# Turning split q and k into stacks with transposing DMAs instead of TensorE, with a new stage order and written-out middle rounds

## The chip, the cores and the metric

The kernel runs on one core of one Trainium2 chip. The metric is the device time of one execution in microseconds; the time before is the median of three runs. A profile is one further execution under the hardware profiler.

## The reference, cut to what matters

The input is x of 4 sequences of 1024 tokens with 128 features. A first block adds an attention block (16 heads of 8 features, normalised q and k, a bias by relative position, causal) with its own MLP; a second one is a mixture of 8 experts (top 2) and one shared expert. A layer norm closes each.

```
xn = rms_norm(x, ln1);  q, k, v = xn @ Wq, xn @ Wk, xn @ Wv        # 16 heads x 8
q, k = q * rsqrt(sum(q*q) + eps), k * rsqrt(sum(k*k) + eps)         # per head
attn = softmax(where(key before query, (q @ k.T + bias) * scale, -1e6))
y = (attn @ v) @ Wo + x;  z = rms_norm(y, ln2)
x = layernorm(x + relu(z @ W1) @ W2 + y)
gates = top 2 of softmax(x @ Wr)
x = layernorm(x + SCALE * (shared(x) + sum over the 2 experts of gate * expert(x)))
```

## The kernel before

A batch is one sequence of 1024 tokens, 8 tiles of 128. Its work has three parts. Part A squares and normalises x, transposes it, projects it to q, k and v, and normalises and splits q and k. Part B is the attention. Part C is everything behind it up to the routing: output projection, MLP, layer norm, choice of experts and the scatter of the rows to DRAM. There are rounds -1 to 4: round v does part A of batch v+1, part B of batch v and part C of batch v-1, as far as these exist. Round -1 is A alone, round 0 is A and B, rounds 1 and 2 are all three, round 3 is B and C, round 4 is C alone, with the shared expert beside it. Then come the experts and the last layer norm. On TensorE, ScalarE, VectorE and GpSimd rounds 1 and 2 are one loop body (Fori).

A round has 48 blocks. Heads go in groups of four; each group has two chunks of 512 queries, and a block is one tile of 128 keys of one chunk (12 blocks a group). For a block TensorE computes the scores of the four heads (L570) into four PSUM banks in turn, VectorE adds the bias near the diagonal (L1230, L1235), ScalarE takes exponentials (L860), and one block later TensorE multiplies them with v (L587). The list STAGES says behind which block each step of A and C stands; every engine walks the same list and does its own share of each step, in this order, so a step that waits holds up all that follows it on its engine.

Scores are exact to float32 although their operands are bf16: each of q and k is cut into three bf16 parts (steps "split", five for each half of the tokens, L1144 to L1172, VectorE), laid out as 64 slots for each token and head, in k_tok and q_tok, tokens on partitions. The semaphore qk_split counts the halves. Scores need the slots on partitions. This turning is the step "stack": for each of k and q and each of 8 pairs of heads TensorE makes eight 128x128 bf16 transposes against an identity (L629) into PSUM bank A, and VectorE copies k's (L1182), ScalarE q's (L824) to k_t and q_t. The first four of the 16 stacks of a batch stand at the end of the round before it, blocks 43 to 45, the other twelve ("carry_stack") in blocks 0 to 24 of its own round. Bank A also takes the steps x_t (transposed x), qkv and v_mean. Scores of a group wait until its stacks are copied (L564); the splits of the next batch wait until the last stack of this one has left k_tok and q_tok (L1158).

In round -1 TensorE also runs the set-up of the bias (L545 to L556), at stage 7, before that stage's own steps. SyncE loads inputs, then the bias, then waits for the last stack and the last bias addition (L481, L482) before it loads the expert weights over the same memory; it does nothing else during the rounds.

The scatter of part C (L1017) is 16 indirect DMAs of GpSimd behind the choice of experts (step "place", L1339); the step "stored" waits for them before the next round's GpSimd steps.

Of the kernel before, what the change touches and what calls it, by code (L numbers as in the profile page):

```python
# [7 lines left out]
ALU = mybir.AluOpType  # L8
# [59 lines left out]
TINY = 1e-30  # L68
RD_COUNT = [sum(2 if m % QCHUNKS == 0 else 1 for m in range(n + 1)) for n in range(NCHUNK)]
# [10 lines left out]
def later(b):  # L80
# [13 lines left out]
    (0, "x_square", 0), (0, "carry_stack", 4),  # L94
    (2, "carry_stack", 5),
    (3, "o_t", 0), (3, "carry_stack", 6), (3, "x_var", 0), (3, "x_norm", 0), (3, "o_t", 1),
    (4, "y", 0), (4, "carry_stack", 7),
    (5, "y", 1), (5, "y_square", 0),
    (6, "carry_v", 3), (6, "x_t", 0),
    (7, "x_t", 1), (7, "y_var", 0),  # L100
    (8, "qkv", 0),
    (9, "qkv", 1), (9, "y_norm", 0),
    (10, "qkv", 2), (10, "y_t", 0),
    (11, "qkv", 3), (11, "y_t", 1),
    (12, "h", 0), (12, "qkv", 4),
    (13, "qk_square", 0), (13, "qk_ss", 0), (13, "qkv", 5),
    (14, "qkv", 6), (14, "h", 1),
    (15, "carry_stack", 8), (15, "qk_rs", 0),
    (16, "qk_rs", 1), (16, "h", 2), (16, "qk_rs", 2), (16, "qkv", 7),
    (17, "carry_stack", 9), (17, "h", 3), (17, "qk_n", 0),  # L110
    (18, "carry_stack", 10), (18, "z", 0),
    (19, "qk_square", 1), (19, "carry_stack", 11), (19, "z", 1), (19, "qk_ss", 1),
    (20, "qk_rs", 3), (20, "carry_stack", 12), (20, "z", 2),
    (21, "z", 3), (21, "carry_stack", 13),
    (22, "qk_rs", 4), (22, "h", 4), (22, "carry_stack", 14),
    (23, "h", 5),
    (24, "qk_rs", 5), (24, "h", 6), (24, "carry_stack", 15),
    (25, "h", 7), (25, "split", 0),
    (26, "z", 4),
    (27, "z", 5), (27, "split", 1), (27, "split", 2),  # L120
    (28, "split", 3), (28, "z", 6), (28, "z", 7), (28, "centre", 0), (28, "v_mean", 0),
    (29, "split", 4),
    (30, "v", 0), (30, "c_square", 0),
    (31, "c_var", 0),
    (32, "v", 1), (32, "qk_n", 1),
    (34, "split", 5), (34, "x1", 0), (34, "x1_t", 0),
    (35, "x1_t", 1),
    (36, "logits", 0),
    (37, "shift_logits", 0), (37, "split", 6), (37, "route", 0),
    (39, "route", 1),  # L130
    (40, "rank", 0), (40, "place", 0),
    (41, "v", 2), (41, "place", 1), (41, "split", 7), (41, "split", 8), (41, "gates_t", 0), (41, "split", 9),
    (42, "gates_t", 1),
    (43, "stack", 0), (43, "b2", 0), (43, "stack", 1),
    (44, "stack", 2), (44, "b2", 1),
    (45, "scatter", 0), (45, "stack", 3),
# [21 lines left out]
CARRIED = range(GROUP, 2 * PAIRS)  # L158
CARRIED_LAST = CARRIED[-1]
USES_A = [(s, n) for row in ORDER for s, n in row if s in ("x_t", "qkv", "v_mean", "stack", "carry_stack")]  # L160
OWN_A = [u for u in USES_A if u[0] != "carry_stack"]
CARRY_A = [u for u in USES_A if u[0] == "carry_stack"]
NOWN, NBOTH = len(OWN_A), len(USES_A)


def a_at(bb, name, n):


    if name == "stack" and n in CARRIED:
        if isinstance(bb, int) and bb == BATCH - 1:  # L170
            return NOWN + NBOTH * bb + CARRY_A.index(("carry_stack", n))
        return NOWN + NBOTH * bb + USES_A.index(("carry_stack", n))
    if later(bb):
        return NOWN + NBOTH * (bb - 1) + USES_A.index((name, n))
    return OWN_A.index((name, n))


ALL_A = NOWN + NBOTH * (BATCH - 1) + len(CARRY_A)

# [1395 lines left out]
```

## Time and profile before

| What | Value |
|---|---|
| Time, median of 3 runs | 842.21 us (841.8 to 842.43) |
| Profiled execution | 843.2 us, span of its instructions 841.4 us |
| TensorE matmul busy | 689.7 us, 82% of the span, 5323 instructions |
| VectorE busy | 526.5 us, 63% |
| ScalarE busy | 508.8 us, 60% |
| GpSimd busy | 276.9 us, 33% |
| Mean granted TensorE clock | 0.922 |

The names in a row are lines of the kernel: L629 is line 629. PE is TensorE (PEld its weight loads), DVE is VectorE, ACT is ScalarE, POOL is GpSimd, SP is SyncE. In a timeline a row has the start, the length, the engine, the line and the operation with its count, and in brackets how long the engine was idle before it and what ended that. Attention round 0 runs from 65.6 to 173.5 us of the span, round 1 to 305, round 2 to 431.8, round 3 to 546, round 4 to about 652; the experts and the last norm fill the rest.

### The profile page before, as it was taken

Reading aid. Unit: us, or ns where it says so; the run is one execution under the profiler, and the core shown is the slowest. Engines: PE = TensorE matmul, PEld = TensorE weight load, DVE = VectorE, ACT = ScalarE, POOL = GpSimd, SP = SyncE. Lnnn points to the kernel's source line nnn. Section 1 sums busy time; section 2 is a strip of 40 time slices with the busy share of each in tenths; the row PEclk is TensorE's granted clock in tenths of the full one; section 3 lists DMA queues with packets and bytes.
Section 4 is the critical chain, followed back from the end, with each engine's and each line's share of the span. In section 5 each row is a group of like instructions: output and inputs, shape, how many; then the busy total and the mean of one; then the engine's idle time right before and its main releaser. Section 6 shows DMA issues by size and latency. Waiting matters only on the chain.

```text
span 841.4 us, 16769 instructions
## 1 busy us (share of the span) xinstructions
PE 689.7 (82%) x5323; PEld 388.3 (46%) x5323; DVE 526.5 (63%) x1306; ACT 508.8 (60%) x1140; POOL 276.9 (33%) x228
## 2 busy tenths in 40 slices
PE   2518988889998879998889997978998999999700
PEld 2203232243443334443343442355666999999700
DVE  4674698666887855888876457620433556656455
ACT  0207888788876658876678877732432555555405
POOL 4301010114105355104263004550461344445553
PEclk9858999999998889999899999898999999999955
DMA  7900000000000010000010000170011222222163
GB/s 190 128 0 2 1 1 1 1 2 2 2 1 1 18 38 2 2 2 1 8 47 1 1 2 1 33 219 0 1 42 43 60 68 66 67 65 66 54 200 100
DMA packets 40824, 32.39 MB, mean 39 GB/s; under 512 B 6743, under 2 KB 35970, under 8 KB 40738
## 3 DMA queue, kind: packets, MB, share of 16 engines
q1 hardware_dynamic: 36006, 22.31, 11.2%
q0 software_dynamic: 4352, 8.99, 3.0%
q8 instruction: 37, 0.61, 0.3%
q14 instruction: 33, 0.27, 0.1%
q10 hardware_dynamic: 396, 0.22, 0.1%
HBM read 20.03 MB, written 12.53 MB: 39 GB/s over the span
## 4 chain that ended last, share of the span: by engine, by line
PE 57%; DVE 15%; ACT 11%; issue 7%; POOL 4%; DMA 4%; DVEq 1%; SPq 1%; ACTq 0%; POOLq 0%
PE ps L587 11%; ACT probs L860 8%; PE ps L570 8%; PE ps L775 6%; PE ps L783 6%; PE ps L664 4%; PE ps L658 3%; PE ps L629 3%; PE ps L715 3%; PE ps L613 2%; PE ps L708 2%; POOL rows L1017 2%; DVE ps L1230 2%; PE ps L597 2%; DVE ps L1235 1%
## 5 line engine op out<-in xcount | busy, mean ns | idle before, releaser
L860 ACT ACTIVATE probs<-ps 128x512 f32<-128x512 f32 (+2 forms) x640 | 308.5, 571 | 93.3 <-DVE ps L1230 37.8
L587 PE MATMUL ps<-probs,v_one 128*9 128x512 f32 (+3 forms) x1536 | 167.8, 510 | 22.5 <-ACT probs L860 22.0
L570 PE MATMUL ps<-qt_mem,kt_mem 64*128 64x512 bf16 (+3 forms) x768 | 131.4, 344 | 16.9 <-ACT probs L860 9.1
L1230 DVE TENSOR_TENSOR ps<-ps,mem 128x240 f32<-128x240 f32 (+1 forms) x320 | 101.8, 381 | 49.0 <-PE ps L570 47.5
L1049 POOL DMA_INDIRECT picked<-kt_mem,qt_mem x72 | 69.3, 962 | 95.4 <-DVE kt_mem L1458 93.3
L570 PEld LDWEIGHTS ps<-qt_mem,kt_mem 64*128 64x128 bf16 x768 | 35.4, 94 | 119.0 <-ACT probs L860 87.2
L1017 POOL DMA_INDIRECT rows<-stage,idx x64 | 63.3, 988 | 69.9 <-DVE idx L1339 51.7
L1235 DVE TENSOR_TENSOR ps<-ps,mem 128x256 f32<-128x256 f32 (+1 forms) x128 | 63.6, 543 | 34.0 <-PE ps L570 33.3
L629 PE MATMUL ps<-id_b,mem 128*128 128x128 bf16 x512 | 42.0, 229 | 29.8 <-DVE mem L1171 25.9
L629 PEld LDWEIGHTS ps<-id_b,mem 128*128 128x128 bf16 x512 | 32.2, 102 | 61.0 <-DVE mem L1171 26.2
L587 PEld LDWEIGHTS ps<-probs,v_one 128*9 128x9 f32 x1536 | 23.1, 89 | 75.9 <-issue 41.3
L896 ACT ACTIVATE mem<-ps,kt_mem 128x128 f32<-128x128 f32 x144 | 41.0, 370 | 26.5 <-PE ps L775 26.5
L1458 DVE TENSOR_SCALAR kt_mem<-ps,qt_mem 128x128 f32<-128x128 f32 x72 | 25.2, 350 | 50.2 <-PE ps L783 50.2
L824 ACT COPY qt_mem<-ps 128x1024 bf16<-128x1024 bf16 x32 | 33.0, 1031 | 37.5 <-PE ps L629 37.4
L996 POOL TENSOR_TENSOR y<-c_work 128x1024 f32<-128x1024 f32 x4 | 10.2, 2549 | 136.1 <-DVE c_work L1290 136.1
L846 ACT ACTIVATE probs<-ps,s_b 128x512 f32<-128x512 f32 x32 | 22.0, 687 | 44.5 <-PE ps L708 44.5
L775 PE MATMUL ps<-mem,kt_mem 128*128 128x128 f32 x288 | 38.0, 275 | 0.0
L783 PE MATMUL ps<-kt_mem,mem 128*128 128x128 f32 x288 | 37.9, 275 | 0.0
L969 POOL TENSOR_TENSOR a_work<-qkv 128x1024 f32<-128x1024 f32 x8 | 15.4, 1922 | 67.0 <-ACT qkv L822 65.3
L658 PE MATMUL ps<-c_t,w 128*128 128x512 f32 x64 | 35.6, 655 | 1.5 <-DVE y L1285 0.8
L664 PE MATMUL ps<-w,h_t 128*128 128x128 f32 x256 | 34.2, 283 | 1.4 <-ACT h_t L837 1.4
L715 PE MATMUL ps<-s_w,probs 128*128 128x128 f32 x256 | 32.1, 287 | 3.8 <-ACT probs L846 2.7
(199 smaller groups left out, 1165.0 us busy)
## 6 DMA issues: line engine op xcount, KB each, us to landing
qt_mem<-rows SPq DMA_DIRECT2D x72, 65.0 KB, 1.8
mem<-in_moe_w SPq DMA_DIRECT2D x2, 2048.0 KB, 14.0
xs<-in_x SPq DMA_DIRECT2D x4, 512.0 KB, 7.2
qt_mem<-picked SPq DMA_DIRECT2D x4, 512.0 KB, 6.0
kt_mem<-picked SPq DMA_DIRECT2D x4, 512.0 KB, 6.1
out<-xs SPq DMA_DIRECT2D x4, 512.0 KB, 3.2
mem<-bias_line SPq DMA_DIRECT2D x8, 240.0 KB, 9.8
picked<-kt_mem,qt_mem POOLq DMA_INDIRECT x72, 2.2
```

The source lines that it names most:

```text
L570: nc.tensor.matmul(ps[:, BANK_SCORES + unit % SCORE_SLOTS, cols], k_t[part, pair, P * j:P * (j + 1)], q_t[part, pair, CHUNK * qc + lo:CHUN ...
L587: mm = nc.tensor.matmul(ps[32 * h:32 * h + HD + 1, BANK_O, lo:CHUNK], v_one[:, j, GROUP * g + h, :], probs[:, unit % PROB_SLOTS, at:at + w ...
L629: last = nc.tensor.transpose(bank[:, P * t:P * (t + 1)], src[:, t, 2 * pair:2 * pair + 2, :].rearrange("p h s -> p (h s)"), id_b[:])
L658: nc.tensor.matmul(bank, w_1[:, P * c:P * (c + 1)], c_t[:, CHUNK * half:CHUNK * (half + 1)], start=True, stop=True).then_inc(c_full, 1)
L664: last = nc.tensor.matmul(tile_cols(bank, t), h_t[:, c, P * t:P * (t + 1)], w_2[:, c, :], start=(c == 0), stop=(c == FC - 1))
L775: last = nc.tensor.matmul(ps[:, k % HBUF, SLOTS * c:SLOTS * (c + 1)], x_w[k % WBUF][:, P * c:P * (c + 1)], x_xt[:, k % XTBUF, :], start=Tr ...
L783: last = nc.tensor.matmul(ps[:, 4 + k % 2, 0:E], x_h[:, k % HBUF, c, :], x_w[k % WBUF][:, HIDDEN + E * c:HIDDEN + E * (c + 1)], start=(c = ...
L860: nc.scalar.activation(probs[:, slot, cols], ps[:, bank, cols], ACT.Exp).then_inc(exp_done, 1)
L1017: nc.gpsimd.indirect_dma_start(out=rows, out_offset=bass.IndirectOffsetOnAxis(ap=idx[:, k, t:t + 1], axis=0), in_=stage[:, k, t, 0:ROW], i ...
L1049: nc.gpsimd.indirect_dma_start(out=picked, out_offset=bass.IndirectOffsetOnAxis(ap=x_rows[:, k, E:E + 1].bitcast(U32), axis=0), in_=x_y[:, ...
L1230: nc.vector.tensor_tensor(bank, bank, bias_near[:, first, off:off + hi - lo], ALU.add).then_inc(near_added, 1)
L1235: nc.vector.tensor_tensor(both, both, bias_near[:, first:first + 3:2, off:off + hi - lo], ALU.add).then_inc(near_added, 1)
```

## The change

The step "stack" leaves TensorE, ScalarE and VectorE. SyncE issues transposing DMAs instead, from k_tok and q_tok to k_t and q_t: for each batch, each group of four heads and each half of the tokens one for k and one for q, 128 partitions by 1024 bf16 each. To make their sources contiguous, qkv, qk_n, k_tok, q_tok and v_one are laid out by pair of heads first, then tile. Each group has a semaphore, stacked[g], on which the scores of that group and the splits of the next batch wait. The bf16 identity and its load go. qk_n is one multiplication for q and k in place of two. STAGES is reordered, and the loop over rounds 1 and 2 is written out on the four engines.

```diff
 STAGES = [
-    (0, "x_square", 0), (0, "carry_stack", 4), (2, "carry_stack", 5),
-    (3, "o_t", 0), (3, "carry_stack", 6), (3, "x_var", 0), (3, "x_norm", 0), (3, "o_t", 1),
-    (4, "y", 0), (4, "carry_stack", 7), (5, "y", 1), (5, "y_square", 0),
-    (6, "carry_v", 3), (6, "x_t", 0), (7, "x_t", 1), (7, "y_var", 0), (8, "qkv", 0),
+    (4, "x_square", 0), (4, "o_t", 0), (4, "x_var", 0), (5, "o_t", 1), (6, "y", 0),
+    (7, "y", 1), (7, "x_norm", 0), (7, "x_t", 0),
+    (8, "carry_v", 3), (8, "y_square", 0), (8, "x_t", 1),
+    (9, "qkv", 0), (9, "y_var", 0), (9, "y_norm", 0),
...
-    (25, "h", 7), (25, "split", 0), (26, "z", 4),
+    (17, "qk_rs", 2), (17, "qk_n", 0), (17, "h", 2), (17, "split", 0),
+    (18, "qk_square", 1), (18, "h", 3), (18, "qk_ss", 1), (18, "v", 0),
...
-    (37, "shift_logits", 0), (37, "split", 6), (37, "route", 0), (39, "route", 1),
-    (40, "rank", 0), (40, "place", 0),
-    (41, "v", 2), (41, "place", 1), (41, "split", 7), (41, "split", 8), (41, "gates_t", 0), (41, "split", 9),
-    (42, "gates_t", 1), (43, "stack", 0), (43, "b2", 0), (43, "stack", 1),
-    (44, "stack", 2), (44, "b2", 1), (45, "scatter", 0), (45, "stack", 3),
+    (36, "logits", 0), (36, "shift_logits", 0), (37, "split", 7), (37, "v", 2),
+    (39, "split", 8), (39, "route", 0), (40, "route", 1), (40, "v_mean", 0),
+    (41, "rank", 0), (41, "place", 0), (41, "place", 1), (41, "split", 9),
+    (42, "gates_t", 0), (42, "gates_t", 1), (43, "b2", 0), (43, "scatter", 0), (44, "b2", 1),
     (47, "stored", 0),
 ]
...
+            def stack(bb, g, half):
+                if g == 0:
+                    sp.wait_ge(qk_split, 2 * bb + half + 1)
+                if bb and half == 0:
+                    sp.wait_ge(scores_ready, NSTEP * (bb - 1) + GROUP * (QUAD0 + [NBLK])[g + 1])
+                first = HALF * (HEADS * half + GROUP * g)
+                for src, dst in ((k_tok, k_t), (q_tok, q_t)):
+                    sp.dma_start_transpose(
+                        dst[:, g, half].rearrange("p (n s) -> p n s", s=P),
+                        src[:, first:first + HALF * GROUP, :].rearrange("p n s -> p (n s)")).then_inc(stacked[g], 16)
...
-            sp.wait_ge(a_full, ALL_A)
+            for bb in range(BATCH):
+                for g in range(QUADS):
+                    for half in range(2):
+                        stack(bb, g, half)
+            for g in range(QUADS):
+                sp.wait_ge(stacked[g], STACKED * BATCH)
...
-                if i == QUAD0[g] and h % 2 == 0:
-                    pe.wait_ge(a_free, a_at(b, "stack", 2 * pair + 1) + 1)
+                if i == QUAD0[g] and h == 0:
+                    pe.wait_ge(stacked[g], STACKED * (b + 1))
...
-                    for t in range(TILES):
-                        last = nc.tensor.transpose(bank[:, P * t:P * (t + 1)],
-                                                   src[:, t, 2 * pair:2 * pair + 2, :].rearrange("p h s -> p (h s)"),
-                                                   id_b[:])
...
-                    nc.scalar.copy(q_t[:, n // 2, :], bank.bitcast(BF16)).then_inc(a_free, 1)
...
-                    nc.vector.tensor_copy(k_t[:, n // 2, :], ps[:, BANK_A, :].bitcast(BF16)).then_inc(a_free, 1)
...
                         if n == 0 and later(bb):
-                            dve.wait_ge(a_full, a_at(bb - 1, "stack", CARRIED_LAST) + 1)
+                            for g in range(QUADS):
+                                dve.wait_ge(stacked[g], STACKED * bb)
...
-            with pe.Fori(1, BATCH - 1) as v:
+            for v in range(1, BATCH - 1):
                 round_(v, True, True, True)
```

## Rows read from the trace of the kernel before

**Rows 1.** Windows by round: length; busy PE, PEld, DVE, ACT, POOL; clock; DMA

```profile
65.60:173.50 107.90, 96.48 (x767) 31.20 (x765) 79.30 (x199) 89.06 (x179) 11.63 (x9) 0.96 0.00 1
173.50:305.00 131.50, 118.54 (x940) 50.40 (x940) 97.83 (x251) 95.86 (x195) 43.56 (x32) 0.94 0.03 9
305.00:431.80 126.80, 117.97 (x940) 49.98 (x940) 97.84 (x251) 95.88 (x195) 42.96 (x32) 0.94 0.03 8
431.80:546.00 114.20, 105.76 (x876) 43.06 (x876) 71.20 (x196) 90.32 (x185) 31.87 (x26) 0.97 0.03 10
```

**Rows 2.** Chain of waits by line, rounds 0 to 3, shares of each round

```profile
by line: ACT probs L860 26.8%; PE ps L587 17.2%; PE ps L570 12.8%; DVE ps L1235 6.1%; issue 5.5%; PE ps L629 4.9%; DVE ps L1230 3.9%; ACT qt_mem L824 3.6%; PE ps L613 2.9%; DVE qk_step L1124 2.9%; PE ps L597 2.6%; DVE kt_mem L1182 1.9%; DVE
by line: PE ps L587 21.8%; PE ps L570 14.0%; issue 11.6%; ACT probs L860 8.2%; PE ps L664 6.1%; PE ps L658 5.2%; PE ps L613 4.7%; PE ps L629 4.3%; DVE ps L1230 3.0%; PE ps L597 3.0%; PE ps L700 1.7%; PE ps L673 1.6%; PE ps L645 1.5%; PE ps 
by line: PE ps L587 23.1%; PE ps L570 15.7%; issue 11.2%; ACT probs L860 7.5%; PE ps L664 6.4%; PE ps L658 5.4%; PE ps L629 5.2%; PE ps L613 4.9%; DVE ps L1230 2.8%; PE ps L597 2.8%; PE ps L700 1.7%; PE ps L645 1.6%; PE ps L678 1.5%; PE ps 
by line: PE ps L587 16.7%; ACT probs L860 15.3%; PE ps L570 11.7%; POOL rows L1017 9.3%; PE ps L664 7.1%; issue 6.0%; PE ps L658 5.3%; PE ps L629 3.5%; PE ps L597 2.6%; DVE ps L1230 2.4%; DVE ps L1235 2.3%; PE ps L645 1.7%; POOL y L996 1.7%
```

**Rows 3.** Waits of TensorE's weight loads, round 0: us, times, longest

```profile
PEld ps L570 <- ACT probs L860: 27.5, 65, 1.6
```

**Rows 4.** Windows of L629 (PE, PEld) and of L824 (ACT): length, busy

```profile
58.00:65.60 7.60, 4.03 (x32) 3.08 (x32) 0.50 0.00 0
sum 594.00, PE 41.99 PEld 32.25; mean PE 7.00 PEld 5.37
65.60:173.50 107.90, 9.24 (x9) 0.96 0.00 1
```

**Rows 5.** DMA issues: count, KB each, median us to landing

```profile
xs<-in_x SPq DMA_DIRECT2D x4, 512.0 KB, 7.2
mem<-in_moe_w SPq DMA_DIRECT2D x2, 2048.0 KB, 14.0
mem<-bias_line SPq DMA_DIRECT2D x8, 240.0 KB, 9.8
```

**Rows 6.** Timeline, end of round 1, VectorE's last splitting step: start, length

```profile
288.27 0.41 DVE L1171 COPY mem<-mem 128x512 int32<-128x512 int32 x1
```

**Rows 7.** Timeline, step from round 1 to round 2, TensorE

```profile
300.59 0.62 PE L587 MATMUL ps<-probs,v_one 128*9 128x256 f32 x8 [0.84 <-ACT probs L860]
305.08 1.15 PE L570 MATMUL ps<-qt_mem,kt_mem 64*128 64x512 bf16 x4 [3.87 <-issue]
```

**Rows 8.** Timeline, step into round 0, TensorE

```profile
58.90 1.04 PE L629 MATMUL ps<-id_b,mem 128*128 128x128 bf16 x8 [25.94 <-DVE mem L1171]
65.64 0.61 PE L570 MATMUL ps<-qt_mem,kt_mem 64*128 64x512 bf16 x2
66.82 0.61 PE L570 MATMUL ps<-qt_mem,kt_mem 64*128 64x512 bf16 x2 [0.56 <-ACT qt_mem L824]
```

**Rows 9.** Timeline, projection of batch 0 and bias set-up

```profile
14.22 1.09 PE L609 MATMUL ps<-id_f,a_work 128*128 128x128 f32 x4 [14.22 <-POOL a_work L962]
15.24 0.23 DVE L1207 TENSOR_SCALAR o_s<-o_s,top_c 16x32 f32<-16x32 f32 x1
15.39 1.28 ACT L820 ACT_TABLE_LOAD   x1 [15.39 <-PE ps L609]
16.62 0.20 PE L551 MATMUL ps<-id_f,o_s 16*32 16x16 f32 x1
16.68 0.58 ACT L820 COPY qk_n<-ps 128x512 f32<-128x512 f32 x1
17.41 3.59 PE L554 MATMUL ps<-o_s,o_tok 32*128 32x16 f32 x16 [0.58 <-DVE o_s L1212]
22.72 7.76 PE L613 MATMUL ps<-w_qkv,qk_n 128*128 128x384 f32 x16 [0.67 <-ACT qk_n L820]
```

**Rows 10.** Timeline, start of round 4, VectorE and GpSimd

```profile
555.07 0.69 DVE L1272 TENSOR_TENSOR y<-ps,xs 128x512 f32<-128x512 f32 x1 [0.20 <-PE ps L645]
559.75 1.89 POOL L984 TENSOR_TENSOR c_work<-y 128x1024 f32<-128x1024 f32 x1 [6.69 <-DMA rows<-stage,idx]
```

More of the change, by code:

```diff
@@ L106 @@
[L106 to L114, printed above, removed]
@@ L127 @@
[L127 to L130, printed above, removed]
-    (40, "rank", 0), (40, "place", 0),
-    (41, "v", 2), (41, "place", 1), (41, "split", 7), (41, "split", 8), (41, "gates_t", 0), (41, "split", 9),
[L133 to L136, printed above, removed]
+    (4, "x_square", 0), (4, "o_t", 0), (4, "x_var", 0),
@@ new lines @@
+    (29, "centre", 0),
+    (30, "qk_n", 1),
+    (31, "c_square", 0), (31, "c_var", 0),
+    (32, "split", 5),
+    (34, "split", 6), (34, "x1", 0), (34, "x1_t", 0),
+    (35, "v", 1), (35, "x1_t", 1),
+    (36, "logits", 0), (36, "shift_logits", 0),
+    (37, "split", 7), (37, "v", 2),
+    (39, "split", 8), (39, "route", 0),
+    (40, "route", 1), (40, "v_mean", 0),
+    (41, "rank", 0), (41, "place", 0), (41, "place", 1), (41, "split", 9),
+    (42, "gates_t", 0), (42, "gates_t", 1),
+    (43, "b2", 0), (43, "scatter", 0),
@@ L137 @@
+    (44, "b2", 1),
     (47, "stored", 0),
@@ L154, in in_turns @@
     return not later(bb) and use[0] == "qkv" and use[1] > 0
[L158 to L163, printed above, removed]
-def a_at(bb, name, n):
[L169 to L178, printed above, removed]
+USES_A = [(s, n) for row in ORDER for s, n in row if s in ("x_t", "qkv", "v_mean")]
+def a_at(bb, name, n):
+    return len(USES_A) * bb + USES_A.index((name, n))
 C_USES = [(s, n // CT if s == "z" else n) for row in ORDER for s, n in row
@@ L374, in bass_postln_attention_moe @@
         qk_split = sem("qk_split")
+        stacked = [sem(f"stacked{g}") for g in range(QUADS)]
         v_copied = sem("v_copied")
@@ L810, in a_stage @@
             def a_stage(bb, name, n):
-                if name not in ("x_t", "qkv") and not (name == "stack" and n % 2):
+                if name not in ("x_t", "qkv"):
                     return
@@ L883, in _ @@
             round_(0, True, True, False)
-            with act.Fori(1, BATCH - 1) as v:
+            for v in range(1, BATCH - 1):
                 round_(v, True, True, True)
@@ L1038, in _ @@
             round_(0, True, True, False)
-            with pool.Fori(1, BATCH - 1) as v:
+            for v in range(1, BATCH - 1):
                 round_(v, True, True, True)
@@ L1213, in _ @@
             dve.wait_ge(shift_ps, 3)
-            set_up(nc.vector.tensor_copy(shift_q.rearrange("p t h -> p (t h)"), ps[:, 2, 0:TILES * HEADS]))
+            for half in range(2):
+                n = HALF * HEADS
+                set_up(nc.vector.tensor_copy(
+                    shift_q[:, n * half:n * (half + 1)].rearrange("p (g t h) -> p t g h", g=PAIRS, t=HALF),
+                    ps[:, 2, n * half:n * (half + 1)].rearrange("p (t g h) -> p t g h", g=PAIRS, t=HALF)))
             for part in range(3):
-                place = q_tok[:, :, :, SHIFT0 + part]
+                place = q_tok[:, :, SHIFT0 + part]
                 set_up(nc.vector.tensor_copy(place, shift_q))
@@ L1395, in _ @@
             round_(0, True, True, False)
-            with dve.Fori(1, BATCH - 1) as v:
+            for v in range(1, BATCH - 1):
                 round_(v, True, True, True)
```

142 lines of the change are left out of this document (54 added, 88 removed), and 9 rows, old and new, of the table STAGES.

## The prediction

> **What bounds the kernel now.** I read the views in this order: the engines' busy time by round, the chain of waits by line in each round, the waits of TensorE in one round, and then the timelines at the places that the change touches (the step into the first attention round, the step from the second round to the third, the end of the last one).
>
> The four attention rounds take 107.9, 131.5, 126.8 and 114.2 us [rows 1]. In the two middle ones, where projection, attention and the rest of the block run beside each other, TensorE is busy for 118.5 of 131.5 us and 118.0 of 126.8 us, ScalarE and VectorE for 96 to 98 us each. The chain agrees: of rounds 1 and 2 its named leading lines are TensorE's, L587 (probabilities times v), L570 (scores), L664 and L658 (the MLP), and the exponentials of L860 hold only some 8% [rows 2]. Round 0 is another case: its chain has 26.8% in L860, and TensorE's weight loads for scores waited 27.5 us in 65 places for an exponential [rows 3]. There the loop score, bias, exponential, score bank sets the pace as much as TensorE does. So a microsecond taken from TensorE should count nearly whole in rounds 1 and 2, one taken from ScalarE too in round 0.
>
> **The change part by part.**
>
> *The transposes and copies that go.* L629 with its identity operand is 512 bf16 transposes, 41.99 us of TensorE time, 4.03 of it before round 0 and 38.0 in the rounds; of their copies out of PSUM, ScalarE's (L824) are 9.24 us in round 0, and VectorE's are those of L1182 [rows 4]. What of it lay on the path is read from the chain [rows 2]:
> - round 0: (4.9 + 3.6 + 1.9)% of 107.9 us = 11.2 us (L629, L824, L1182)
> - round 1: 4.3% of 131.5 = 5.7 us; round 2: 5.2% of 126.8 = 6.6 us; round 3: 3.5% of 114.2 = 4.0 us (L629 alone; the copies are not among the leading lines)
>
> The sum is 27.5 us. Its ends: the removed TensorE time, 38.0 us, if all of it counts, and zero if other waits fill each gap. I take the chain's 27.5, as it lies nearest to what rounds 1 and 2 show, where TensorE is the line of work nearly throughout. Next late after it are the exponentials: round 0 still has 89.06 - 9.24 = 79.8 us of ScalarE in what would be 96.7 us, so the pace is not yet ScalarE's.
>
> *The transposing DMAs that come.* Per batch there are 16 of 256 KB (k and q, four groups of heads, two halves), 64 in all, one after the other on SyncE's queue. The trace has none. The nearest rows in the same queue with an SBUF end [rows 5]: the expert weights, 2048 KB in 14.0 us, are 1.75 us for 256 KB; x, 512 KB in 7.2 us, 3.6 us; the skewed bias, 240 KB in many short runs, 9.8 us, that is 10.5 us for 256 KB. I take 1.75 us, since each partition's source here is one run of 2 KB, as wide as a weight row, and nothing else uses the queue then. In the rounds this is hidden: the last splitting step of round 1 ends at 288.7, 12.5 us before TensorE runs out of that round's work at 301.2 [rows 6, 7], and the group needed first wants two transposes after it, 3.5 us. The other twelve, of which the last four must also wait for that round's last scores, have until the next split, now placed at block 17 of 48, some 45 us into the round (17/48 of 126.8). From 12.5 + 45 = 57 us for 14 transposes follows the point where the cover is gone: 4.1 us each.
>
> A rule of the Trainium skill speaks against the change: VectorE: DVE Perf Modes, section "The three transpose paths", gives 1309 ns for a 128x128 bf16 transpose by DMA and 390 ns for one on TensorE. In the trace eight on TensorE take 1.04 us [rows 8]. By the page's figure a transfer of eight blocks would take 10.5 us, an estimate; by its DMA: Bandwidth & Descriptors ("Latency and other measured facts", 261 GB/s) it would take 1.0 us. No row decides between them.
>
> *The step into round 0.* Now the splits end at 58.9, four groups of transposes and copies follow, and the first pair's scores start at 65.64, the second pair's at 66.82 [rows 8]. Two things happen there. First, the set-up of the bias on TensorE runs ahead of stage 7, and x_t 0 has moved from stage 6 to 7, so it falls behind the set-up. L551 needs L1207 (done 15.47), so L554 can start some 1.15 us earlier, at 16.3, and ends 3.6 us later at 19.9; then x_t 0 (1.1), the table load (1.28), its copy (0.58), x_t 1 (1.1), its copy (0.58): the projection starts at 24.6 where it started at 22.72 [rows 9], 1.9 us later, and all up to the split with it, to 60.8. Second, the two transposes of half 1: 60.8 + 3.5 = 64.3, with the time to the first byte perhaps 66. Against 65.64 and 66.82 that is 0 within a microsecond (10.5 us each: 81.8, a loss of 15).
>
> *Rounds written out.* At the jump back from round 1 to round 2 TensorE stands 3.87 us with nothing to wait for [rows 7]. Straight code has no jump: -3.9 us; bounded by 0, if the instructions come as late without it.
>
> *The new order.* The A side starts at block 4, since GpSimd is still scattering rows at block 0; no gain counted. The place of rank goes from block 40 to 41, of the last routing step from 39 to 40: the scatter behind it ends up to one block (114.2/48 = 2.4 us) later against the round's end. In round 4 that is on the path: y is ready at 555.8, and L984 waited until 559.75 for the scattered rows [rows 10]. Cost 2 us, between 0 and 2.4. Other moves, the new layouts of qkv and v_one, and the one 1024-wide multiply for two of 512, keep their element counts: 0, covered by VectorE's and GpSimd's idle time in rows 1.
>
> The sum: -27.5 - 3.9 + 2.0 + 0 = -29.4 us. Against the profiled execution's 843.2 us (span 841.4 and 1.8 around it) this is 813.8; the median of the runs shown, 842.21, lies 1.0 below it: 812.8, say **813 us**.
>
> **Rivals.**
> - *All of TensorE's removed time counts.* For it: its share of rounds 1 and 2 is 90 to 93%. Against: the score loads' waits in round 0. -38.0 - 3.9 + 2 - 2 (a step into round 0 that is 2 us better) = -42: about **800 us**.
> - *The attention loop fills the gaps.* TensorE's transposes sat in time in which it would have waited for exponentials anyway; only the copies on round 0's chain (3.6%, 3.9 us) and the jump (3.9 us) are saved: **834 us**, up to 842 if the new order eats that. For it: rows 3. Against: rows 2 in rounds 1 and 2.
> - *The transposes are too slow and the kernel ends slower.* The place is SyncE's queue: VectorE's first split of the next batch waits for all 16, and the biases of the scores stand behind that split on VectorE, so attention stops with it. It decides from 4.1 us each. Above it each further microsecond costs 14 us in each of three steps from batch to batch. At the bias row's 10.5 us the queue itself is the bound: two start by 54, the other 62 run from 60.8 to 712, and the last group's 12 blocks (27 us) end at 739 instead of 546: 842 + 193 = **1035 us**. At 5 us it is 813 + 3 x 13 = 852. For it: a row at that rate exists. Against: the short runs of that row, which this source does not have. By the Trainium skill's figure for the three transpose paths the time would be this one.
>
> **How the numbers follow.** Forecast 0.51, all of TensorE's time 0.16, the loop fills the gaps 0.15, slow transposes 0.18. The likeliest gives 813 us; its own range is 803 to 825. The range goes down to 792, below the second case, and up to 848, past the third and the mildest of the fourth; what it leaves out is most of the slow transposes. A difference of 0.2% (1.7 us) is what a measurement here can tell from none. Faster: 0.51 + 0.16 + 0.07 of the third = 0.74; same: 0.05 of the third; slower: 0.18 and 0.03 of the third = 0.21.
>
> **What would show it.** The rows of L629, L824 and L1182 are gone; rounds 1 and 2 have TensorE busy for some 108 us in 120 to 121; a transposing DMA lands within about 2 us of the one before it, and no score load waits for one longer than 1 us after round 0 has begun; round 2 begins without the 3.87 us; the projection of batch 0 starts near 24.6 and the first scores near 65 to 66. It is wrong if VectorE's first split or the first scores of a group wait for a DMA, if score loads wait much more for exponentials than the 27.5 us of round 0, or if the granted clock, 0.94 to 0.97 in the rounds, falls.

## The result and the profile after

The changed kernel takes 818.78 us (median of 4 runs, 815.0 to 820.93) against 842.32 for the kernel before beside it: ratio 0.971, 95% interval 0.9666 to 0.9754. The forecast was 813 us with an own range of 803 to 825. The direction, the range and the hidden transfers came as said; three terms of the sum did not, and their errors partly cancel.

The profiled execution has a span of 818.4 us where it was 841.4. Lines have moved: scores are L566 now (before L570), probabilities times v L583 (L587), exponentials L842 (L860), biases L1209 and L1214 (L1230, L1235), the projection L609 (L613), the transposing DMAs L448. The windows of rounds 0 to 3, to hold against [rows 1]; columns: length, busy PE, PEld, DVE, ACT, POOL, granted clock, DMA share, GB/s:

```profile
65.00:170.05 105.05, 91.50 (x636) 23.62 (x637) 75.39 (x189) 80.40 (x170) 11.57 (x9) 0.92 0.31 53
170.05:287.92 117.87, 108.51 (x817) 41.42 (x814) 91.65 (x241) 89.52 (x187) 35.53 (x26) 0.97 0.24 34
287.92:409.68 121.76, 111.30 (x818) 41.75 (x814) 91.57 (x241) 89.73 (x188) 44.79 (x35) 0.94 0.27 46
409.68:522.90 113.22, 103.63 (x784) 38.74 (x780) 66.97 (x190) 85.62 (x179) 33.34 (x27) 0.95 0.17 32
```

In the kernel before, the rounds took 107.8, 131.65, 126.8 and 114.5 us from first scores to first scores (the last one to the end of its last product). So round 0 lost 2.8 us, round 1 13.8, round 2 5.0, round 3 1.3; the stretch before round 0 lost 0.6, and what follows round 3 grew by 0.4. Forecast were 11.2, 9.6 (with the loop's jump), 6.6, 4.0, 0 and +2.0. Round 0 is the miss to look at. Its chain of waits, by line, and the waits of weight loads for exponentials (us in total, times, longest):

```profile
by line: ACT probs L842 25.0%; PE ps L583 19.8%; PE ps L566 16.1%; DVE ps L1214 9.1%; issue 4.1%; PE ps L593 3.2%; DVE ps L1209 2.8%; DVE qk_ss L1088 2.3%; DVE qk_rs L1111 2.1%; POOL a_work L949 1.8%; PE ps L615 1.6%; PE ps L609 1.6%; DVE q
```

```profile
PEld ps L566 <- ACT probs L842: 41.7, 79, 2.9
```

In [rows 3] that wait was 27.5 us in 65 places. TensorE's transposes are gone from the chain, but the weight loads wait more for exponentials, and VectorE's steps for q and k (L1088, L1111) stand in the chain.

The transposing DMAs, first as the page lists them (operation, count, median us from issue to landing), then the one row of the timeline in which TensorE waits for them:

```profile
kt_mem<-mem SPq DMA_TRANSPOSE x32, 3.5
qt_mem<-mem SPq DMA_TRANSPOSE x32, 3.7
```

```profile
65.00 1.04 PE L566 MATMUL ps<-qt_mem,kt_mem 64*128 64x512 bf16 x4 [30.85 <-DMA qt_mem<-mem]
```

In a burst they leave SyncE's queue 1.3 to 1.4 us apart, and no scores wait for one after round 0 has begun: hidden, as forecast. The Trainium skill's page VectorE: DVE Perf Modes, section "The three transpose paths", gives 1309 ns for one 128x128 block by DMA; here eight blocks in one DMA took 1.33 us of the queue, so its figure does not scale with the blocks of one transfer, and the measurement decides. The prediction's other estimate, 1.0 us, came nearer.

The step from round 1 to round 2 has no stall left (before, [rows 7], 3.87 us), and the start of round 4 waits longer for the scattered rows, to hold against [rows 10]:

```profile
287.37 0.62 PE L583 MATMUL ps<-probs,v_one 128*9 128x256 f32 x8 [0.45 <-ACT probs L842]
287.92 0.67 PE L566 MATMUL ps<-qt_mem,kt_mem 64*128 64x512 bf16 x4
...
531.65 0.69 DVE L1251 TENSOR_TENSOR y<-ps,xs 128x512 f32<-128x512 f32 x1 [0.20 <-PE ps L630]
538.67 1.89 POOL L964 TENSOR_TENSOR c_work<-y 128x1024 f32<-128x1024 f32 x1 [6.84 <-DMA rows<-stage,idx]
```

From the end of y (532.3) GpSimd waits 6.3 us where it waited 4.0.

### The profile page after: what moved, and what is told of

The parts are those of the page before. It is cut to its first block, busy times and chain, and to the rows that moved or that the text cites. A ratio compares the mean times of both kernels' runs of the same rounds, so it can differ in the third digit from the quotient of the medians.

```text
span 818.4 us, 14430 instructions
## 1 busy us (share of the span) xinstructions
PE 660.5 (81%) x4811; PEld 354.7 (43%) x4811; DVE 504.6 (62%) x1267; ACT 481.7 (59%) x1108; POOL 272.4 (33%) x228
## 3 DMA queue, kind: packets, MB, share of 16 engines
q1 hardware_dynamic: 103590, 39.09, 24.6%
## 4 chain that ended last, share of the span: by engine, by line
PE 48%; DVE 20%; ACT 9%; POOL 8%; issue 6%; DMA 5%; SPq 2%; DVEq 1%; POOLq 0%; ACTq 0%
PE ps L583 10%; ACT probs L842 8%; PE ps L566 7%; PE ps L758 6%; PE ps L766 6%; POOL rows L997 5%; PE ps L643 4%; PE ps L649 3%; DVE ps L1214 3%; PE ps L609 2%; PE ps L593 2%; DMA rows<-stage,idx 2%; DVE qk_n L1118 1%; DVE ps L1209 1%; PE ps L693 1%
## 5 line engine op out<-in xcount | busy, mean ns | idle before, releaser
L842 ACT ACTIVATE probs<-ps 128x512 f32<-128x512 f32 (+2 forms) x640 | 309.0, 570 | 132.6 <-DVE ps L1209 75.1
L583 PE MATMUL ps<-probs,v_one 128*9 128x512 f32 (+3 forms) x1536 | 171.1, 519 | 19.3 <-ACT probs L842 16.3
L566 PE MATMUL ps<-qt_mem,kt_mem 64*128 64x512 bf16 (+3 forms) x768 | 136.6, 345 | 49.8 <-DMA qt_mem<-mem 30.8
L1209 DVE TENSOR_TENSOR ps<-ps,mem 128x240 f32<-128x240 f32 (+1 forms) x320 | 102.2, 382 | 39.2 <-PE ps L566 37.4
L566 PEld LDWEIGHTS ps<-qt_mem,kt_mem 64*128 64x128 bf16 x768 | 35.8, 94 | 181.1 <-ACT probs L842 119.8
L1214 DVE TENSOR_TENSOR ps<-ps,mem 128x256 f32<-128x256 f32 (+1 forms) x128 | 63.5, 543 | 34.2 <-PE ps L566 33.8
L583 PEld LDWEIGHTS ps<-probs,v_one 128*9 128x9 f32 x1536 | 22.9, 89 | 72.4 <-issue 42.3
L976 POOL TENSOR_TENSOR y<-c_work 128x1024 f32<-128x1024 f32 x4 | 7.6, 1892 | 127.7 <-DVE c_work L1269 127.7
L649 PEld LDWEIGHTS ps<-w,h_t 128*128 128x128 f32 x256 | 29.9, 191 | 12.1 <-ACT h_t L819 7.5
L758 PEld LDWEIGHTS ps<-mem,kt_mem 128*128 128x128 f32 x288 | 35.0, 192 | 0.1
L766 PEld LDWEIGHTS ps<-kt_mem,mem 128*128 128x128 f32 x288 | 35.0, 192 | 0.0
```

Source lines behind the costliest of these rows:

```text
L566: nc.tensor.matmul(ps[:, BANK_SCORES + unit % SCORE_SLOTS, cols], k_t[part, g, j // CT, at_k:at_k + P], q_t[part, g, qc, at_q + lo:at_q + ...
L583: mm = nc.tensor.matmul(ps[32 * h:32 * h + HD + 1, BANK_O, lo:CHUNK], v_one[:, 2 * g + h // 2, j, h % 2, :], probs[:, unit % PROB_SLOTS, a ...
L649: last = nc.tensor.matmul(tile_cols(bank, t), h_t[:, c, P * t:P * (t + 1)], w_2[:, c, :], start=(c == 0), stop=(c == FC - 1))
L758: last = nc.tensor.matmul(ps[:, k % HBUF, SLOTS * c:SLOTS * (c + 1)], x_w[k % WBUF][:, P * c:P * (c + 1)], x_xt[:, k % XTBUF, :], start=Tr ...
L766: last = nc.tensor.matmul(ps[:, 4 + k % 2, 0:E], x_h[:, k % HBUF, c, :], x_w[k % WBUF][:, HIDDEN + E * c:HIDDEN + E * (c + 1)], start=(c = ...
L842: nc.scalar.activation(probs[:, slot, cols], ps[:, bank, cols], ACT.Exp).then_inc(exp_done, 1)
```

## The experiments

Theory A: in round 0 the loop of scores, bias and exponential sets the pace, so the removed work lay in its gaps. Theory B: the new stage order costs what the removal gave. Theory C: TensorE's clock falls when its transposes go, and the round does not get shorter for it. Medians in us, and from each profiled execution the first scores, the lengths of rounds 0 to 2 and the rest up to the end of the span:

| kernel | time | first scores | round 0 | round 1 | round 2 | rest |
|---|---|---|---|---|---|---|
| before | 842.3 | 65.6 | 107.8 | 131.65 | 126.8 | 409.5 |
| before, rounds written out | 832.7 | 65.1 | 107.4 | 125.1 | 125.7 | 406.5 |
| changed, old order, work put back | 825.3 | 62.6 | 104.6 | 123.6 | 125.0 | 406.8 |
| changed, old order | 812.0 | 63.8 | 100.7 | 120.1 | 121.3 | 404.8 |
| changed | 818.8 | 65.0 | 105.05 | 117.9 | 121.8 | 408.7 |

Each row is one profile. The DMAs of the changed kernel slowed within their cover (below) gave rounds 1 and 2 other by 1.9 and 2.3 us, so differences of these rounds under about 2.5 us are not read. Round 0 is steadier: the changed kernel, its version with the loop and the one with slower DMAs have 105.05, 104.93 and 104.96 us.

**Attention alone in round 0.** The A part of batch 1 moves out of round 0 into a stage of its own.

```diff
-            round_(0, True, True, False)
+            round_(0, False, True, False)
+            round_(0, True, False, False)
```

> Round 0's attention stands alone (scores, biases, exponentials, probabilities times v), and the projection, normalisation and splitting of batch 1 follow in a stage of their own before round 1; everything else is the changed kernel. Only the length of round 0 is read, from the first scores to the last exponential (the whole becomes some 45 us longer or more). In the changed kernel round 0 took 105.05 us, the forecast gave it 96.7. Theory A (the loop of scores, bias, exponential sets the pace in round 0, and what the change took out lay in its gaps): the loop alone takes 95 to 103 us, so that the forecast's 96.7 was at or below what the loop alone can do. Theory B (the new order of the stages costs what the removal gave): the loop alone is well below, 90 us or less. Theory C (TensorE's clock falls where its transposes go): the granted clock of this round is well under the 0.92 of the changed kernel, and its length 105 us or more although nothing else runs.

The window from the first scores to the last exponential, and then its chain by line:

```profile
65.42:162.00 96.58, 83.37 (x596) 20.23 (x596) 51.31 (x139) 75.35 (x160) 0.00 (x0) 0.91 0.18 32
```

```profile
by line: ACT probs L843 38.6%; PE ps L583 22.6%; PE ps L566 18.0%; DVE ps L1217 6.8%; PE ps L593 5.7%; issue 4.2%; DVE ps L1212 3.5%; DVE a_stat L1086 1.2%; DVEq L1209 0.0%
```

The loop alone takes 96.6 us although no engine is busy for more than 83.4 of them: exponentials, scores and products follow one another in its chain. The forecast's 96.7 us for round 0 would have needed all of batch 1's projection and splitting to fit into gaps without a loss. Theory A's number came. C's did not: the clock was 0.91 against 0.92 in the changed kernel, and the round was shorter. This is one run, and its 96.6 us are the loop's time at that clock; what the loop takes at the 0.96 of the kernel before [rows 1] was not measured. TensorE's weight loads wait for exponentials about as long as in the changed kernel:

```profile
PEld ps L566 <- ACT probs L843: 42.6, 77, 1.7
```

**The old stage order.** STAGES of the kernel before, without its stacks, in the changed kernel.

```diff
-    (17, "qk_rs", 2), (17, "qk_n", 0), (17, "h", 2), (17, "split", 0),
+    (17, "h", 3), (17, "qk_n", 0),
...
-    (41, "rank", 0), (41, "place", 0), (41, "place", 1), (41, "split", 9),
+    (40, "rank", 0), (40, "place", 0),
+    (41, "v", 2), (41, "place", 1), (41, "split", 7), (41, "split", 8), (41, "gates_t", 0), (41, "split", 9),
```

> The changed kernel with the stage order of the kernel before (without its stages for the stacks). Theory A (the loop): round 0 within 2 us of 105.05, rounds 1 to 3 within 2 us each of 117.9, 121.8 and 113.2; the end of the last round some 2 us better by the scatter's place (the wait for rows 4 us again where it is 6.3): 815 to 820 us in all. Theory B (the order): round 0 shorter by 5 us or more, 97 to 100, all in all 811 or less. Theory C (the clock): as A, with the half-clock stretches of round 0 in the same places.

812.04 us (809.74 to 814.57, ratio 0.9658, 0.9627 to 0.9688): faster than the changed kernel by 6.7 on the medians, by 4.4 (0.5%) on the two ratios. The intervals of the ratios just overlap; the runs do not (the changed kernel's fastest took 815.0). Round 0's 4.4 us are the clearest part. Round 0's chain, by line:

```profile
by line: ACT probs L846 31.0%; PE ps L587 27.5%; PE ps L570 20.1%; DVE ps L1218 4.6%; PE ps L597 4.5%; PE ps L613 4.0%; issue 2.8%; DVE ps L1213 2.5%; PE ps L619 1.7%; PE ps L609 1.2%; DVEq L1210 0.1%
```

VectorE's steps for q and k are gone from it, and the biases' share falls from 11.9% (L1214, L1209) to 7.1% (L1218, L1213). The waits of weight loads for exponentials do not tell the two orders apart; here too they are 41.7 us:

```profile
PEld ps L570 <- ACT probs L846: 41.7, 83, 1.7
```

The whole and round 0, 100.7 us, lie between the two theories, nearer to B's numbers. Of round 0's miss (11.2 - 2.8 = 8.4 us) the order is 4.4; the other 4 are what round 0 still takes beyond the loop alone.

**TensorE's transposes back, without copies.** Results are unused.

```diff
+                    for n in old_places(i, a, b):
+                        pe.wait_ge(a_free, used_a[0])
+                        for t in range(TILES):
+                            nc.tensor.transpose(ps[:, BANK_A, 448:512].bitcast(BF16), spare[:, 0:P], spare_id)
```

> The changed kernel with eight bf16 transposes of a constant on TensorE at each of the 60 places in the rounds where the kernel before turned a stack, results unused, no copies; each group waits, as before, until its PSUM bank is free. That adds back 60 x 0.63 = 38 us of TensorE time: 10.1 us in each of rounds 0 to 2, 7.6 in round 3. The forecast's way of counting (the share of the chain): +5.3, +5.7, +6.6, +4.0 us in rounds 0 to 3, 21.6 in all, 840 us. Theory A (the loop): below 2 us in round 0, 4 to 7 in rounds 1 and 2 each, 1 to 2 in round 3, 830 to 835 in all. Theory C (the clock): round 0 gets no longer or shorter, the half-clock stretches of round 0 at 113 to 137 us disappear, and the mean clock rises above 0.93.

832.62 us (831.89 to 836.51), 13.8 more than the changed kernel. The added group in the rounds, by line (busy us, mean ns of one):

```profile
L747 PE MATMUL ps<-id_f,ones_f 128*128 128x128 bf16 x480 | 37.4, 220 | 1.7 <-ACT qkv L822 1.7
```

Rounds 0 to 2 grew by 3.7, 3.7 and 4.8 us, the rest by -0.1: 37.4 us of TensorE work cost 12 us of span. That is theory A's total (830 to 835) and not the chain's (840), but round 0's share is twice what A allowed it. One half of C came: the mean granted clock of the runs rises from 0.922 to 0.930. Behind its start round 0 still has two stretches at 0.50, as the changed kernel has, and it gets longer all the same.

**The copies back, without transposes.**

```diff
+                    for n in old_places(i, a, b):
+                        if n % 2:
+                            nc.scalar.copy(spare_act, ones_f[:, 0:1].to_broadcast([P, 2 * CHUNK]))
...
+                        if n % 2 == 0:
+                            nc.vector.tensor_copy(spare_dve, ones_f[:, 0:1].to_broadcast([P, 2 * CHUNK]))
```

> The changed kernel with a copy of 128x1024 to bf16 (results unused, from a constant in SBUF) on ScalarE or VectorE, alternating, at each of the 60 places where the kernel before copied a stack out of PSUM: 8 and 8 in each of rounds 0 to 2, 6 and 6 in round 3, about 1.03 us each on ScalarE and 0.69 us on VectorE, no TensorE work. The forecast's way of counting: +5.9 us in round 0 (3.6 and 1.9% of its chain), 0 in the others, 825 us in all. Theory A (the loop, in which each ScalarE copy stands ahead of an exponential): +3 to 8 us in round 0 and 2 to 5 in each of the others, 828 to 838 in all; that the copies and not TensorE's transposes were what the middle rounds gained by. Theory C (the clock): nothing over 2 us in any round.

834.77 us (830.34 to 838.66), 16.0 more. The copies by line (busy us, mean ns):

```profile
L872 ACT CAST x_all<-ones_f 128x1024 bf16<-128x1024 f32 x30 | 32.2, 1075 | 0.0
L1387 DVE CAST x_all<-ones_f 128x1024 bf16<-128x1024 f32 x30 | 20.9, 698 | 0.2
```

Round 0 grew by 5.2 us, round 1 by 7.6, round 2 by nothing. The forecast counted copies in round 0 alone (5.9), since they were not among the leading lines of the other chains [rows 2]. That they cost twice as much as the transposes in round 1 is what the chain did not tell. The whole lies in A's range, with round 1 above it and round 2 below.

**VectorE's q and k stages at their old places, the rest new.**

```diff
-    (17, "qk_rs", 2), (17, "qk_n", 0), (17, "h", 2), (17, "split", 0),
+    (17, "h", 2), (17, "qk_n", 0),
...
-    (37, "split", 7), (37, "v", 2),
+    (37, "v", 2), (37, "split", 6),
...
+    (41, "rank", 0), (41, "place", 0), (41, "place", 1), (41, "split", 7), (41, "split", 8), (41, "split", 9),
```

> The changed kernel with VectorE's stages of q and k (squares, sums, roots, products and splitting steps) back at the blocks where the kernel before had them, every other stage at its new place. With all stages at their old places round 0 took 100.7 us instead of 105.05, the stretch before it 1.2 us less, and the end from the last round on 3.9 us less. Theory A (in round 0 it is VectorE's stages of the splitting that stand in the loop at worse places): round 0 100 to 102 us, round 1 up to 2 us longer than 117.9, the stretch before round 0 and the end as in the changed kernel, 813 to 817 us in all. Theory B (round 0 lost by the places of the others, or by the clock): round 0 within 1.5 us of 105.05, 817 to 821 us.

827.59 us (826.46 to 829.43): slower by 8.8, where both theories had at most 821. Round 0 is 103.3, 1.7 below the changed kernel. Until block 37 it is 3.6 us ahead of it (79.5 us into the round against 83.1; with the whole old order 79.0), so VectorE's stages make up most of what the old order gains there; about 2 us are lost again at blocks 38 and 39, while the granted clock is 0.50 (145.3 to 152.2 us). Rounds 1 and 2 are 125.0 and 125.9. The timeline at block 41 of round 1 shows where that arises:

```profile
274.85 1.34 DVE L1310 TENSOR_TENSOR at<-at,ps 128x8 f32<-128x8 f32 x7
...
277.42 0.69 DVE L1136 CAST mem<-qk_n 128x1024 bf16<-128x1024 f32 x1
278.15 0.69 DVE L1140 TENSOR_TENSOR mem<-qk_n,mem 128x512 bf16<-128x512 f32 x1
278.76 0.68 DVE L1141 TENSOR_TENSOR mem<-qk_n,mem 128x512 bf16<-128x512 f32 x1
279.48 0.99 DVE L1146 COPY mem<-mem 128x512 int32<-128x512 int32 x2
...
281.75 0.81 DVE L1208 TENSOR_TENSOR ps<-ps,mem 128x112 f32<-128x112 f32 x4
282.06 2.56 ACT L841 ACTIVATE probs<-ps 128x512 f32<-128x512 f32 x5 [2.98 <-DVE ps L1208]
282.71 1.36 PE L565 MATMUL ps<-qt_mem,kt_mem 64*128 64x512 bf16 x3 [1.64 <-ACT probs L841]
```

Ranks, places and three splitting steps now stand at one block. From 274.85 to 281.75 VectorE works without a bias; ScalarE then waits 2.98 us for the bias, and TensorE 1.64 us for the exponential. From the first scores of block 43 to those of block 46 it takes 11.8 us in round 1 and 12.6 in round 2, where the changed kernel takes 7.6 in both: 9.3 us together, about the whole loss. A stage's price lies in what else VectorE does at that block, and half of one order need not fit the rest of another.

**Set-up and routing earlier.**

```diff
-    (7, "y", 1), (7, "x_norm", 0), (7, "x_t", 0),
+    (6, "y", 0), (6, "x_norm", 0), (6, "x_t", 0),
+    (7, "y", 1),
...
-    (37, "split", 7), (37, "v", 2),
-    (39, "split", 8), (39, "route", 0),
+    (37, "split", 7), (37, "v", 2), (37, "route", 0),
+    (39, "split", 8), (39, "route", 1),
...
```

> The changed kernel with x_norm 0 and x_t 0 one block earlier (6, ahead of the bias set-up on TensorE) and routing, rank and place back at blocks 37, 39, 40, 40 and 41; all else in the new order. If the forecast's two small terms are what they were said to be: the projection of batch 0 starts 1.3 to 2 us earlier, the first scores 1.2 us earlier (63.8 instead of 65.0), and the wait for the scattered rows at the start of round 4 is 4 us or less behind y instead of 6.3, so 813.5 to 816.5 us with rounds 0 to 3 unchanged within 1.5 us. The rival: the end did not gain by the routing's place but by the splits' (then only the 1.2 us at the start come: 817 to 819).

Both local terms came: first scores at 63.5 instead of 65.0, and the wait for rows behind y 2.1 us instead of 6.3. The time did not follow, 821.67 us (818.94 to 826.42): round 1 took 121.4 us, 3.6 more, and rounds 0 and 2 some 2 more each, of which round 2's cannot be told by one profile. Routing now stands beside the splits of blocks 37 to 39. The trace puts a loss behind it: from the first scores of block 39 to those of block 41 round 1 takes 9.3 us and round 2 9.2, against 4.3 and 4.6 in the changed kernel, and a part is made up later. That routing beside splits is its cause is argued from the run before, not shown.

**The loop.** Once the changed kernel with its loop, once the kernel before with its rounds written out.

```diff
-            for v in range(1, BATCH - 1):
+            with pe.Fori(1, BATCH - 1) as v:
```

> The changed kernel with the middle rounds as a loop on four engines again instead of written out. If the jump costs what the forecast took from the trace of before, the step from round 1 to round 2 shows a TensorE stall of 3.9 us again: 822 to 823.5 us. The rival that instructions come late without a jump too, or that the stall was hidden in part: within 1.7 us of the changed kernel. A third way: more than that, since in round 1 the changed kernel gained 13.8 us of which only 9.6 were forecast.

> The kernel before with its middle rounds written out and nothing else changed. By the forecast's term 3.9 us are gone: 837 to 839 us, ratio 0.995. If the jump's stall is taken up elsewhere (TensorE waits for the exponentials at the start of round 2 instead), within 1.7 us of before. If the loop costs more than its stall (register offsets, instruction fetch), 835 or less.

832.62 us with the loop (826.09 to 833.47), 13.8 more than without; 832.74 us for the kernel before written out (831.61 to 834.58, ratio 0.9893, 0.9866 to 0.9919), 9.3 less than with the loop. In both it is the last case of the expectation that came: the loop costs more than its stall. The step in the changed kernel with its loop, timeline and then windows:

```profile
291.75 0.62 PE L583 MATMUL ps<-probs,v_one 128*9 128x256 f32 x8 [0.45 <-ACT probs L842]
296.95 1.15 PE L566 MATMUL ps<-qt_mem,kt_mem 64*128 64x512 bf16 x4 [4.59 <-issue]
```

```profile
289.00:292.00 3.00, 1.97 (x24) 0.55 (x24) 2.27 (x6) 2.39 (x7) 2.20 (x3) 1.00 1.10 212
292.00:295.00 3.00, 0.36 (x8) 0.00 (x0) 0.10 (x1) 0.54 (x2) 2.39 (x3) 0.75 1.33 156
295.00:298.00 3.00, 1.05 (x4) 0.31 (x4) 0.41 (x2) 0.00 (x0) 2.11 (x3) 0.50 1.13 213
298.00:301.00 3.00, 2.86 (x17) 0.66 (x20) 2.86 (x9) 2.87 (x7) 2.37 (x3) 0.50 1.55 170
301.00:304.00 3.00, 3.00 (x14) 0.79 (x8) 0.20 (x1) 0.73 (x2) 0.51 (x1) 0.55 1.03 155
```

The stall is 4.59 us, and it is paid twice: from within it until 303.7 us the granted clock is 0.50, 1.2 GHz, and the four first scores take 1.15 us where they took 0.67. In the written-out kernel the clock is at 0.50 for 3.4 us there (297.4 to 300.8). Between the last scores of round 1 and the end of the scores of round 2's first chunk (blocks 0 to 3) lie 14.0 us instead of 7.2. That is half of the 13.8 us; the other half lies spread over rounds 1 and 2, and its cause stays open. The Trainium skill's page Advanced Engine Details and Errata, section "Control Flow Timing", gives some 108 ns for a compare and branch; the stall here is forty times that, so by that figure the branch alone does not make it.

**Work put back in the old order.** Both additions above, in the changed kernel with the old order.

```diff
+                    for n in old_places(i, a, b):
...
+                            nc.tensor.transpose(ps[:, BANK_A, 448:512].bitcast(BF16), spare[:, 0:P], spare_id)
...
+                            nc.scalar.copy(spare_act, ones_f[:, 0:1].to_broadcast([P, 2 * CHUNK]))
...
+                            nc.vector.tensor_copy(spare_dve, ones_f[:, 0:1].to_broadcast([P, 2 * CHUNK]))
```

> The changed kernel with the old stage order, and with the 60 groups of TensorE transposes and the 60 copies put back as in the two runs before, beside the transposing DMAs (results unused). What then differs from the kernel before with its rounds written out (832.7 us) is the DMAs, the new layouts and the freer waits. If DMAs and layouts cost nothing, and the removal is what the change gained: 831 to 835 us. If the two parts add up as they did alone on the changed kernel (13.8 and 16.0 us): 839 to 843 us. If each hides in the other's gaps: 820 to 828 us.

825.33 us (824.36 to 827.8): the third way, each hides in part in the other's gaps, and the two together cost 13.3 us, no more than one alone in the new order. The same work on the same engines costs 7.4 us less here than in the kernel before with its rounds written out, 2.5 of them ahead of round 0 and 2.8 in it. What is missing there is the tie from split to transpose to copy to scores, the old layouts, and the transposes of batch 0 ahead of round 0; which of these gives the 7.4 us was not separated.

**TensorE busy ahead of round 0.**

```diff
+            for half, count in ((1, 24), (2, 20)):
+                pe.wait_ge(qk_split, half)
+                for _ in range(count):
+                    nc.tensor.matmul(ps[:, BANK_OT, 0:2 * P], spare[:, 0:P], spare[:], start=True, stop=True)
```

> The changed kernel with the old stage order (812.0 us as run before), and TensorE at work on matmuls of constants, results unused, from the end of batch 0's first half of splitting to just ahead of the first scores, 44 of 128x256. In every kernel so far the granted clock is 0.5 from the start to about 71 us, some 7 us into round 0. If it is TensorE's idleness ahead of round 0 that leaves it there, the granted clock is 1.0 when the first scores start, and the first blocks take 1.5 to 2 us less: 809.5 to 811 us. If the clock does not follow, or the loop of exponentials takes the gain back: 811.5 to 813.5. If the extra matmuls end late: first scores after 65 us, 813 or more. It also repeats the measurement of the old order: near 812 and not near the changed kernel's 818.8.

815.12 us (811.91 to 819.0): no gain. The windows from 61 us on:

```profile
61.00:64.00 3.00, 1.79 (x13) 1.19 (x10) 0.00 (x0) 0.00 (x0) 0.00 (x0) 0.87 0.71 111
64.00:67.00 3.00, 1.03 (x4) 0.13 (x4) 1.07 (x4) 0.62 (x2) 0.00 (x0) 0.70 1.02 191
67.00:70.00 3.00, 2.96 (x12) 0.53 (x12) 1.96 (x5) 2.98 (x7) 0.00 (x0) 0.50 1.01 185
```

The clock rose to 1.00 at 61.8 us (0.87 over this window), but the matmuls ended 2.4 us ahead of the first scores, and as round 0 began the clock was at 0.50 again, until 72 us. (It is not at 0.5 all the way from the start, as the expectation has it: in the changed kernel it reads 1.00 from 27.8 to 38.0 us.) From 72 us on it stays at 1.00 to the end of round 0, where the old order has two stretches at 0.50. The two rounds, this one and the old order's:

```profile
65.19:164.03 98.84, 87.53 (x637) 23.51 (x638) 74.54 (x189) 80.60 (x170) 11.62 (x9) 0.97 0.29 52
63.83:164.51 100.68, 90.42 (x637) 23.69 (x638) 74.48 (x189) 80.64 (x170) 11.62 (x9) 0.92 0.29 53
```

The same work is 1.8 us shorter at the higher clock; first scores 1.4 us later and the rounds behind take that back. Whether matmuls that last until the first scores would gain was not tried. The time lies midway between the 812.0 of the old order and 818.8.

**Slower transposing DMAs.** Each waits for the landing of the one before; in the second kernel each is also done twice.

```diff
                 for src, dst in ((k_tok, k_t), (q_tok, q_t)):
-                    sp.dma_start_transpose(
+                    for _ in range(TIMES):
+                        sp.dma_start_transpose(
...
+                        done += 16
+                        sp.wait_ge(stacked[g], done)
```

> The changed kernel with each transposing DMA issued only when the one before has landed, some 3.5 us each instead of 1.33. By the forecast's threshold (hidden until 4.1 us each) only the first scores come later, by the landings ahead of the first group, 2 to 4 us, and the first scores of each later round by up to 2 us: 820 to 826 us. The rival that the queue already bounds the rounds: over 830 us.

> As the run before it, and each transposing DMA done twice, so some 7 us for each of the 16 of a batch. By the forecast's rule (above 4.1 us each costs 14 us a microsecond in each of three steps, as VectorE's first split of the next batch waits for all sixteen and the biases stand behind it): 818.8 + 14 x 2.9 x 3 = about 940 us, between 920 and 960, and the trace shows VectorE's first split waiting for a DMA for some 40 us in each of three rounds. The rival that only the first group of each round waits: 830 to 850 us.

821.43 us (818.48 to 824.37) and 941.95 us (941.57 to 942.34). At 3.1 us each the transfers are hidden but for the first scores (67.7); at 6.2 us they bound the kernel, at the place that the rival named. VectorE's wait (us in total, times, longest), and one of the three in the timeline:

```profile
DVE mem L1142 <- DMA qt_mem<-mem: 93.5, 3, 32.8
```

```profile
293.80 0.69 DVE L1142 CAST mem<-qk_n 128x1024 bf16<-128x1024 f32 x1 [30.82 <-DMA qt_mem<-mem]
```

The 123 us more than in the changed kernel are 93.5 us of that wait and 13.8 of later first scores; the other 16 were not traced further, but the clock falls in these stalls (0.51 from 127 to 165 us; mean 0.864 over the run). The wait itself is near the forecast's rule: 14 x (6.2 - 4.1) x 3 = 88.

## Why the prediction was right, and where not

*The direction and the time.* The sum held within 6 us because its errors have both signs, and that is luck. By the steps of the table: writing out the rounds -9.3 (from the comparison in which it ran), the DMAs, layouts and freer waits -7.4, the removed work -13.3, the new order +6.7. The forecast had -3.9, nothing of its own, -27.5 and +2.0. The steps depend on their order and carry a few us of doubt: writing out the rounds is worth 13.8 in the changed kernel, so that with the loop kept all the rest gave 9.4 us (841.99 to 832.62) of the 25.5 forecast. By the ratios to the kernel before beside each run the four steps are -9.0, -6.1, -13.6 and +4.4. Two of the forecast's own signs of being wrong came: the waits of score loads for exponentials in round 0 (41.7 us for 27.5) and a lower clock there (0.92 for 0.96).

*Removed work: the term that was mis-sized.* The 27.5 us taken from the chain's shares compare with 7.4 + 13.3 = 20.7 in the old order, and with 14.0 in the new. By stretch, kernel before written out against changed kernel with the old order: round 0 6.7 (forecast 11.2), round 1 5.0 (5.7), round 2 4.4 (6.6), round 3 and the rest 1.8 (4.0), ahead of round 0 1.25 (0). Every stretch of the chain promised too much, round 0 by most, 4.5 us; the 0.7 to 2.2 us of the others are within what is not read. The step that failed is "the pace is not yet ScalarE's", drawn from ScalarE's busy time: the loop of three engines took 96.6 us alone with none of them full, just what the forecast gave the whole round. [rows 3] pointed there, and the forecast used it as a rival (834) rather than as a bound on round 0's term.

*Part of it may go back through the clock.* In 71 runs of 12 kernels (all that ran more than once, but for the slowest transfers), each run held against the mean of its own kernel, one more microsecond at 1.2 GHz (twice one minus the mean granted clock, times the run's time) goes with 0.35 us more (correlation 0.84). A correlation does not say which of the two makes the other; at the loop's jump the clock fell behind a wait. With the work put back the mean granted clock is 0.931, without it 0.920: 17 us more at the low level, some 6 us as an estimate by that rate. That a lower clock does cost time is borne out by round 0 of the run with matmuls ahead: with the same work and some 9 us less at 1.2 GHz it was 1.8 us shorter, in one profile. In round 0 the clock is 0.96 with the work (before, written out, put back in the old order) and 0.92 without it in either order, so the loop and the clock may both stand behind that round's miss; their shares were not separated. The forecast named a falling clock as a sign that it would be wrong, but priced it at nothing.

*Rounds written out.* The mechanism was right, the size was not: the stall of [rows 7] is the smaller part of what the loop costs; the clock at 0.50 behind it and a slower round about it are the rest.

*The new order.* Priced at +2.0 for the scatter alone. The scatter's place is well read: eight kernels with the new places wait 4.2 to 6.5 us behind y, six with the old ones 2.0 to 4.0. What was set at 0, "covered by VectorE's and GpSimd's idle time", was wrong in round 0, by 4.4 us: busy shares do not show that a chain of VectorE's steps stands ahead of a bias for which the loop waits.

*The transposing DMAs.* Taken 1.75 us each, measured 1.33; hidden, as forecast; and the point from which they decide, 4.1 us each, is bracketed by 3.1 us (hidden) and 6.2 us (the kernel's bound).

*The step into round 0.* The first scores were to come at 64.3 to 66 and came at 65.00; the projection was to start at 24.6 and started at 24.04.

## What to carry to other kernels

The share of a removed step in the chain of waits was more than its gain here in every round, and round 0, where several engines hand work round a loop, fell short by most (6.7 of 11.2 us). First find what such a loop takes alone, and count no gain below that. A changed order has its price at the blocks where one engine's steps pile up ahead of what another waits for; list each engine's work block by block, not its share of a round. Of the versions run, transposing DMAs and written-out rounds with the old stage order are the best, 812.0 us.

## What the runs showed of the hardware

A transposing DMA of 256 KB from SBUF to SBUF takes 1.33 us of its queue, follows the one before it in a burst after 1.37 us (some 191 GB/s) and lands 3.1 us after its issue when it is alone. A stall of 4.6 us on TensorE went with some 10 us at 1.2 GHz, from within it on, so that the step cost 6.8 us in all. With less work for TensorE its granted clock was lower, 0.920 for 0.931 on the mean; by the correlation above, an estimate, that takes back about a third of what the removed work would have given (6 of 13.3 + 6 us).
